# Margin copies image by image, taps over five strips, fewer waits and an earlier normalisation in a two-layer window-attention kernel

## The diff under test

SyncE copies the three margins of an image as soon as its four strips are stored, one image at a time in the strip loop; the loads that need them wait for their count. The five early tap loads go out one for each of five strips of layer 2 (from strip 36). At the start of phase B the load of strip 1 is issued ahead of the store of the last pair of images. In the steady strips (`steady`: an MLP strip and a next strip both exist) TensorE and VectorE leave out waits that another wait, or the order of the work, already covers; `scores` asks for one of the three freed banks and not for all. T2A0 and T2C0 swap banks. VectorE normalises the second half of z2 ahead of the score chain of group 2, and GpSimd repeats its columns ahead of `base_second`. In the opening body VectorE takes the statistics of strip 1 behind both halves of `front_lo`.

```diff
@@ -794,7 +794,7 @@
         END = Ring(["OT1", "OT2", "OT3", "P0", "P1", "P2", "T2A1", "T2C1"], 3, {})
         PAIRS = [(0, 2), (2, 1), (3, 1), (4, 1), (5, 1), (6, 1)]
         LPAIRS = [(0, 2), (2, 2), (4, 2), (6, 1)]
-        T2_USES = [("T2A0", 1), ("T2C0", 0)]
+        T2_USES = [("T2A0", 0), ("T2C0", 1)]
         G_USES = [(f"G{g}", n) for g, n in enumerate((2, 1, 0, 2, 1, 0, 1, 2, 0, 1))]
         L_USES = [("L0", 2), ("L1", 0), ("L2", 1), ("L3", 2)]
         W_USES = [(f"W{n}", n % 2) for n in range(len(PAIRS))]
@@ -872,6 +872,8 @@
         def hi2(i, n):
 
             return 4 * i + n
+
+        TAPS_AT = NS + 4
 
         block = ctx.enter_context(nc.Block())
 
@@ -918,50 +920,51 @@
                         sp.dma_start(dram(ys, off, [[DIM, SHIFT], [YW * DIM, ST], [1, DIM]]),
                                      view(yz, yy * W + W - SHIFT, SHIFT, 0, [[DIM, ST], [1, DIM]])).then_inc(s_yz, 16)
 
-            def repeat_margins(b0, nb):
+            def repeat_margins(b):
 
                 img, row = HP * HP * DIM, HP * DIM
-                for b in range(b0, b0 + nb):
-                    sp.dma_start(dram(xs1, b * img + W * DIM, [[row, H], [1, SHIFT * DIM]]),
-                                 dram(xs1, b * img, [[row, H], [1, SHIFT * DIM]])).then_inc(s_dup, 16)
-                    sp.dma_start(dram(xs1, b * img + H * row, [[row, SHIFT], [1, W * DIM]]),
-                                 dram(xs1, b * img, [[row, SHIFT], [1, W * DIM]])).then_inc(s_dup, 16)
-                    sp.dma_start(dram(xs1, b * img + H * row + W * DIM, [[row, SHIFT], [1, SHIFT * DIM]]),
-                                 dram(xs1, b * img, [[row, SHIFT], [1, SHIFT * DIM]])).then_inc(s_dup, 16)
+                sp.dma_start(dram(xs1, b * img + W * DIM, [[row, H], [1, SHIFT * DIM]]),
+                             dram(xs1, b * img, [[row, H], [1, SHIFT * DIM]])).then_inc(s_dup, 16)
+                sp.dma_start(dram(xs1, b * img + H * row, [[row, SHIFT], [1, W * DIM]]),
+                             dram(xs1, b * img, [[row, SHIFT], [1, W * DIM]])).then_inc(s_dup, 16)
+                sp.dma_start(dram(xs1, b * img + H * row + W * DIM, [[row, SHIFT], [1, SHIFT * DIM]]),
+                             dram(xs1, b * img, [[row, SHIFT], [1, SHIFT * DIM]])).then_inc(s_dup, 16)
 
             def body(i, la, lm, ahead=None):
 
                 if ahead is not None:
                     sp.wait_ge(s_norm[0], i + 2)
+                    if i == NS - 2:
+                        sp.wait_ge(s_dup, 48 * (B - 1))
+                    if i == 2 * NS - SPI - 2:
+                        sp.wait_ge(s_dup, 48 * B)
                     load(xa, s_xa, i + 2, ahead)
+                image, row = divmod(i - 1, SPI)
+                if row == 0 and 1 <= image <= B:
+                    sp.wait_ge(s_xo, 32 * SPI * image)
+                    repeat_margins(image - 1)
+                if TAPS_AT <= i < TAPS_AT + TAPS_EARLY:
+                    n = i - TAPS_AT
+                    late.load_taps(sp, n, late.tok, n * PIECE, late.s_taps)
                 if lm is not None:
                     sp.wait_ge(*m_freed(i, lm, "W5"))
                     store(i - 1, lm)
-                if la is not None and not (isinstance(i, int) and i == 2 * NS - 1):
+                if la is not None and i < 2 * NS - 1:
                     sp.wait_ge(*a_freed(i, "P2"))
-                    nxt = 1 if (isinstance(i, int) and i == NS - 1) or la == 1 else 0
-                    load(xr, s_xr, i + 1, nxt)
+                    load(xr, s_xr, i + 1, 1 if i >= NS - 1 else 0)
 
             load(xr, s_xr, 0, 0)
-            late.store_pair(sp, B // 2 - 1, late.tok, late.s_store)
             sp.wait_ge(s_norm[0], 1)
             load(xa, s_xa, 1, 0)
+            late.store_pair(sp, B // 2 - 1, late.tok, late.s_store)
             body(0, 0, None, 0)
             body(1, 0, 0, 0)
             sp.wait_ge(late.s_store, 16 * WIN * 2)
             for i in range(2, NS - 2):
                 body(i, 0, 0, 0)
-            sp.wait_ge(s_xo, 32 * (NS - 3))
-            repeat_margins(0, B - 1)
-            sp.wait_ge(s_dup, 48 * (B - 1))
-            for n in range(TAPS_EARLY):
-                late.load_taps(sp, n, late.tok, n * PIECE, late.s_taps)
             body(NS - 2, 0, 0, 1)
             body(NS - 1, 0, 0, 1)
             body(NS, 1, 0, 1)
-            sp.wait_ge(s_xo, 32 * NS)
-            repeat_margins(B - 1, 1)
-            sp.wait_ge(s_dup, 48 * B)
             for i in range(NS + 1, 2 * NS - 2):
                 body(i, 1, 1, 1)
             sp.wait_ge(s_yz, 64 * SPI)
@@ -1055,11 +1058,10 @@
                     power(0)
                     turned_rest(0)
                     power(1)
+                    turned_rest(1)
                     if la == 1:
                         pool.wait_ge(*m_freed(i, lm, "L3" if lm == 1 else "W5"))
                         base_second(i, 0, *HALF[0])
-                    turned_rest(1)
-                    if la == 1:
                         base_second(i, 1, *HALF[1])
                 if la == 0:
                     base_first()
@@ -1250,6 +1252,7 @@
 
             def body(i, la, lm, ln, more=True):
                 m = i - 1
+                steady = lm is not None and ln is not None
 
                 def front_lo(hf):
                     t0, nt = HALF[hf]
@@ -1274,7 +1277,8 @@
                         bottom = (n_ % SPI) // (SPI - 1)
                         off = bottom * (2 * HEADS * GK) + (1 + (j == NG - 1)) * HEADS * GK
                         tab = view(keep.tabs, 0, QP, off, [[SX, 2], [1, SX]])
-                    reach(dve, s_ssub, n - 1)
+                    if not steady:
+                        reach(dve, s_ssub, n - 1)
                     v.tensor_tensor(view(sc, 0, QP, 0, [[SX, 2], [1, SX]]), view(so, 0, QP, 0, [[512, 2], [1, SX]]), tab,
                                     ALU.add).then_inc(s_sadd, 1)
 
@@ -1287,14 +1291,16 @@
                     n = n_ * NG + j + 1
                     s3 = sc[:].rearrange("q (g k) -> q g k", k=WT)
                     dve.wait_ge(s_smax, n)
-                    reach(dve, s_exp, n - 2)
+                    if not steady:
+                        reach(dve, s_exp, n - 2)
                     v.tensor_tensor(sm[j % 2][:].rearrange("q (g k) -> q g k", k=WT), s3,
                                     view(mx, 0, QP, 0, [[1, 2 * HEADS], [0, WT]]), ALU.subtract).then_inc(s_ssub, 1)
 
                 def outputs(j):
 
                     n = i * NG + j + 1
-                    dve.wait_ge(s_of, n)
+                    if not steady:
+                        dve.wait_ge(s_of, n)
                     if j < 2 or ln is not None:
                         dve.wait_ge(s_sfull, n + 2)
                     v.reciprocal(view(rd, 0, QP, 0, [[HEADS, 2], [1, HEADS]]),
@@ -1385,13 +1391,12 @@
                     clear_rest()
                 if lm is not None:
                     t_lo(0)
+                    dve.wait_ge(s_pow, 2 * m + 2)
+                    normalise(1, z2, x1, *HALF[1])
                 if la is not None:
                     scores_biased(2, i, la)
                     scores_max(2, i)
                     scores_less_max(2, i)
-                if lm is not None:
-                    dve.wait_ge(s_pow, 2 * m + 2)
-                    normalise(1, z2, x1, *HALF[1])
                 if lm == 1:
                     reach(dve, *linear_freed(i))
                     v.reciprocal(std[:], rs[1][:]).then_inc(s_std, 1)
@@ -1409,7 +1414,7 @@
                 if lm == 1:
                     for n in range(len(LPAIRS)):
                         linear_out(n)
-                if more:
+                if more and la is not None:
                     xa_stats(i + 2)
                 if ln is not None:
                     front_lo(0)
@@ -1417,6 +1422,8 @@
                     outputs_lo(1)
                 if ln is not None:
                     front_lo(1)
+                if la is None and lm is None:
+                    xa_stats(1)
                 if lm is not None:
                     mlp_out(0)
                 if more:
@@ -1468,11 +1475,12 @@
         def _(pe):
             mm, tr = nc.tensor.matmul, nc.tensor.transpose
 
-            def turn(z, hf, bank_of, room, full, name):
+            def turn(z, hf, bank_of, room, full, name, freed_already=()):
                 t0, nt = HALF[hf]
                 for part, f0, rows in (("A", 0, 128), ("C", 128, CR)):
                     use = f"{name}{part}{hf}"
-                    reach(pe, *room(use))
+                    if use not in freed_already:
+                        reach(pe, *room(use))
                     for t in range(nt):
                         c = (t0 + t) * ZW + f0
                         last = tr(bank_of(use)[0:rows, t * TT:(t + 1) * TT], z[:, c:c + rows], keep.ident[0:TT, 0:TT])
@@ -1494,16 +1504,18 @@
                     last.then_inc(m_full(i, lm, use)[0], 1)
 
                 def front_turned(hf):
```

(60 more changed lines are left out.)

## The computation

```python
x2 = relu(x)
sub = conv(x2.reshape(B * C, 1, H, W), f_ana)            # 9 filters, 9x9
x3 = concat([x_trans, x2], axis=1).transpose(0, 2, 3, 1)  # B, 56, 56, 160
for i, (shift, mask) in enumerate(zip((0, 3), (None, MASK1))):
    x3 = _swin_block(x3, shift, mask, ...)
x3 = x3 @ linw + linb
y_trans = conv(ti, f_syn); yc = concat([y_trans, y]); return conv1x1(yc, convw) + convb

def _swin_block(x, shift, mask, ...):
    sc = x
    x = _ln(x, ln1g, ln1b)
    if shift:
        x = roll(x, (-shift, -shift), axis=(1, 2))
    q, k, v = heads(windows(x, 7) @ qkvw + qkvb)          # 5 heads of 32, windows of 49
    attn = softmax(q @ k.T * HEAD_DIM ** -0.5 + bias[None] (+ mask))
    out = (attn @ v) @ projw + projb
    x = sc + roll_back(window_reverse(out))
    h = _ln(x, ln2g, ln2b)
    return x + gelu(h @ w1 + b1) @ w2 + b2
```

## Baseline

| | |
|---|---|
| median of 3 runs | 3029.84 us (3028.69 to 3030.91) |
| profiled execution, its own time | 3028.59 us |
| its span in the trace | 3027.0 us |
| PE busy | 2913.7 us (96%) |
| PE weight loads busy | 2714.5 us (90%) |
| DVE busy | 2223.8 us (73%) |
| ACT busy | 1726.8 us (57%) |
| POOL busy | 815.3 us (27%) |

### One profiled run, no edit

The page is one execution under the profiler, slowest core; times in us unless marked ns, Lnnn a source line. Parts: engine busy times, 40 slices in busy tenths (PEclk is TensorE's granted clock), DMA queues, the critical chain, the costliest instruction groups (busy, mean ns, idle before and its releaser), DMA issues. The chain is left out here.

```text
span 3027.0 us, 96380 instructions
## 1 busy us (share of the span) xinstructions
PE 2913.7 (96%) x39898; PEld 2714.5 (90%) x39898; DVE 2223.8 (73%) x6736; ACT 1726.8 (57%) x4076; POOL 815.3 (27%) x1470
## 2 busy tenths in 40 slices
PE   8869999999999999996999999999999999999799
PEld 6669999999999999996999999999999999999799
DVE  5667777777877777775877877787878787787522
ACT  6446666666666666664656555655566555655321
POOL 8222222222222222222223232232223222322111
PEclk9969999999999999998999999999999999999899
DMA  6421111111111111113111111111111111112284
GB/s 144 147 72 31 33 42 42 42 42 42 42 42 42 42 42 35 32 39 96 38 29 43 43 42 22 43 42 43 29 36 42 43 36 29 43 43 45 55 137 80
DMA packets 210780, 152.38 MB, mean 50 GB/s; under 512 B 15954, under 2 KB 205205, under 8 KB 210331
## 3 DMA queue, kind: packets, MB, share of 16 engines
q1 hardware_dynamic: 207619, 142.41, 20.6%
q10 hardware_dynamic: 1008, 3.44, 0.5%
q0 software_dynamic: 1728, 0.48, 0.1%
HBM read 95.64 MB, written 52.50 MB: 49 GB/s over the span
## 5 line engine op out<-in xcount | busy, mean ns | idle before, releaser
L1597 PE MATMUL rm<-w,ht 128*112 128x160 f32 x4480 | 677.3, 300 | 0.5 <-issue 0.5
L1597 PEld LDWEIGHTS rm<-w,ht 128*112 128x112 f32 x4480 | 620.5, 177 | 12.3 <-issue 0.6
L1048 POOL TENSOR_TENSOR rs<-ln_tmp,mhalf 112x4 f32<-112x4 f32 (+1 forms) x128 | 119.0, 930 | 997.0 <-DVE ln_tmp L1231 997.0
L1146 ACT ACTIVATE ht<-rm 128x336 f32<-128x336 f32 (+1 forms) x448 | 216.5, 491 | 124.5 <-PE rm L147 124.4
L1122 ACT ACTIVATE pt<-pt_ps 113x490 f32<-113x490 f32 x256 | 149.5, 584 | 209.7 <-PE pt_ps L1547 209.7
L1089 ACT ACTIVATE qm<-ra,qpair 128x400 f32<-128x400 f32 x256 | 138.2, 591 | 214.1 <-PE ra L147 214.1
L1002 POOL TENSOR_TENSOR z<-z,one 112x448 f32<-112x448 f32 (+2 forms) x192 | 131.7, 686 | 415.3 <-DVE z L1235 415.3
L1478 PE MATMUL ra<-ident,z 112*128 112x112 f32 (+1 forms) x1280 | 160.4, 265 | 57.5 <-DVE z1t_lo L1261 32.0
L1117 ACT ACTIVATE pr<-sm 113x490 f32<-113x490 f32 x256 | 159.5, 623 | 88.6 <-DVE sm L1291 87.7
L1332 DVE TENSOR_TENSOR ot_lo<-ra,ot_hi 128x98 fp32r<-128x98 f32 x512 | 109.2, 255 | 128.4 <-ACT ot_rest L1129 118.4
L1478 PEld LDWEIGHTS ra<-ident,z 112*128 112x128 f32 (+1 forms) x1280 | 134.2, 136 | 74.4 <-POOL z L1002 37.4
(11 more groups left out here) (276 smaller groups left out, 9210.0 us busy)
## 6 DMA issues: line engine op xcount, KB each, us to landing
xa<-xs SPq DMA_DIRECT2D x128, 245.0 KB
xr<-xs SPq DMA_DIRECT2D x128, 245.0 KB
xs<-xo SPq DMA_DIRECT2D x64, 245.0 KB
ys<-yz SPq DMA_DIRECT2D x64, 245.0 KB
c_y<-ys SPq DMA_DIRECT2D x36, 260.0 KB
xs<-a_tok SPq DMA_DIRECT2D x14, 560.0 KB, 6.5
xs<-tok_late SPq DMA_DIRECT2D x14, 560.0 KB, 6.3
a_nat<-in_x ACTq DMA_DIRECT2D x7, 480.0 KB, 6.1
```

The lines of the kernel that those rows point to most:

```text
L1146: act_(ht[:, f * SN + t0 * TT:f * SN + (t0 + nt) * TT], bank_m(i, lm, use)[:, 0:nt * TT], ACT.Gelu_apprx_tanh).then_inc(m_freed(i, lm, use ...
L1597: last = mm(bank_m(i, lm, use)[0:TT, t * DIM:(t + 1) * DIM], ht[:, c:c + TT], keep.w["w2", lm][:, f * DIM:(f + 1) * DIM], start=(f == 0), ...
```

## A guess before measuring

The prediction took TensorE's pace to bound both attention layers, so only idle time of TensorE or its sequencer could be won. 24 + 18 + 33 + 7 = 82 us, so 2948 us; range 2915 to 2985 us.

## On the chip

The edit saved 2.6% of the run time.

The changed kernel takes 2950.14 us (median of 4 runs, 2948.36 to 2952.52) against 3030.38 us for the one before on the same chip (4 runs, the three of the table of before and one more): the ratio is 0.9736, 95% interval 0.9719 to 0.9753. That is 80.2 us less.

What follows compares the result with a forecast made beforehand.

Steps and rivals of the forecast that it cites:

- The change of layers: Layer 2's first load goes out with normal lead, so TensorE's 22.71 us wait and a low clock vanish: about 24 us.
- The dropped waits: Three fewer waits ahead of scores save 0.18 us twice a strip, 22 us; with other groups' 11 us, together 33 us.
- the other groups that lose waits: Outputs, transposes and MLP products gain 0.15 to 0.2 us a strip from dropped waits: 11 us.
- The second half of z2: In layer 2 its transposes wait 0.51 us a strip for GpSimd, first computing residual base; reordering wins about 18 us.
- The start: Strip 1's load precedes a 4 MB store and VectorE's turned halves no longer wait for it: some 7 of 9.3 us.
- The prediction's rival: Earlier normalisation delays VectorE's score chain; TensorE waits 1.5 us in each of 62 strips: 3040 us; unlikely, slower 0.02.

Runs made afterwards that it cites:

- e2: Changed kernel with waits put back ahead of the four score groups only (5, 3, 4 and 5): 2980.61 us.
- e1: Changed kernel with every dropped wait of TensorE and VectorE put back except those of the score groups: 2950.32 us.
- e4: Changed kernel with GpSimd's order put back, first part of the residual base ahead of the copy of z2's second half: 2954.79 us.
- e5: Changed kernel with the margins of the first seven images copied together again, right ahead of layer 2's first load: 2963.78 us.
- e6: Changed kernel with all 20 tap loads issued together right ahead of layer 2's first load, margins still image by image: 2957.06 us.

## Looking back

### Why the prediction held, and where a step of it did not

**The change of layers, put at 24 us: 24.9 us measured, by the reason given.** In the kernel before, SyncE issued the margins of seven images (16 us), waited for them, issued twenty tap loads (9.4 us), and only then the load of layer 2's first strip. SyncE issues these one behind another, and in the changed kernel that load is issued about 11 us before VectorE takes its data (at 1349.60 and 1360.30 us). With the margins put back together alone, the time was 2963.78 us and TensorE waited 12.08 us; with the taps put back together alone, 2957.06 us and 3.78 us; in the changed kernel, at 2950.14 us, it does not wait. Both parts of the change were needed, the margins the larger one.

**The dropped waits, put at 33 us: 25 us, all of it at one place.** The prediction read from the trace that five waits ahead of the scores cost 0.18 us more than two, twice a strip. That was right, and the size a little low: each of these two places gave 0.20 us, over 62 strips 25 us. It then added 0.15 to 0.2 us a strip for the other groups that lose waits, 11 us. That step failed. With all the other waits put back (1,983 instructions more, 20 a strip on TensorE and 12 on VectorE) the kernel took 2950.32 us against 2950.14 us, and a strip was the same to 0.005 us. With waits put back ahead of the scores only (558 instructions more; 5, 3, 4 and 5 waits ahead of the four groups of a strip, where the kernel before had 5, 2, 5 and 2) it took 2980.61 us. The difference is where the waits stand. Behind the 40 outputs, which start 0.012 us apart in the mean, one instruction with up to two met waits costs nothing, two cost 0.07 us, three 0.17 us (medians of the traces of before, of the changed kernel and of e2), and such instructions start 0.11 us apart on TensorE's sequencer. The slack there is 0.04 us, an estimate from these times. How much slack the other places have was not measured; e1 shows only that the waits put back there cost nothing. The prediction took a cost measured at one place and spread a part of it over others, with no line of the trace that showed a gap there.

**The second half of z2, put at 18 us: 21.7 us, but not by the reason given.** The prediction said that the transposes waited for GpSimd because GpSimd first computed a part of the residual base. The trace of before had it otherwise: GpSimd had ended the base and then stood idle 1.43 us for VectorE. VectorE was late because a subtraction over two SBUF tensors, which stood ahead of the normalisation, took 1.45 us beside GpSimd's base, where it takes 0.67 us alone; in layer 1, with the same order on VectorE and no base at that moment, there was no wait. With GpSimd's old order put back alone the kernel took 2954.79 us, and with VectorE's old order put back alone 2956.29 us: either half of the change brings most of the 0.70 us a strip (0.55 and 0.58), and only both bring all. The size was low as well because the 0.51 us of idle time that the profile gives ahead of these transposes leave out what lies under the recorded end of the last matmul; start to start the loss was 0.70 us.

Beside GpSimd's base the subtraction went from 0.67 to 1.45 us (before) and three `tensor_scalar` from 0.91 to 2.69 us (e4), and in the changed kernel the base's own second operation from 1.56 to 1.87 us beside the subtraction. The reduction and the addition that reads PSUM too stayed at 0.67 us beside the base. What sets these two apart from the others, no run here tests.

**The start, put at 7 us: 6.2 us.** TensorE's wait for VectorE's copies of the turned halves fell from 9.3 to 2.1 us. The change both moves the load of strip 1 ahead of a 4 MB store and lets VectorE take that strip's statistics behind these copies. Before, VectorE stood idle 5.60 us for the load and spent 1.68 us on the statistics ahead of the copies; now the copies do not need the load, so VectorE's order by itself can account for the 7.2 us of this wait. The load went out only 2.0 us earlier, counted from the end of phase A. What its place adds stays open, as no run takes the two apart.

**The prediction's rival, a late score chain that makes TensorE wait 1.5 us a strip: it did not come.** VectorE does the chain of group 2 behind the normalisation and no wait of TensorE for it appears in a steady strip.

**The sum.** 24 + 18 + 33 + 7 = 82 us were forecast, 24.9 + 21.7 + 25 + 6.2 = 77.8 us were found in the traces and 80.2 us in the medians. The forecast of 2948 us lies 2.1 us from the 2950.14 us partly by luck, because one term was 8 us too large and another 3.7 us too small. The main cause of the 80 us is thus three things of about the same size: the queue ahead of one load (24.9 us), the waits between outputs and scores (25 us), and VectorE's lateness in layer 2 (21.7 us).

### What to carry to other kernels

- Count matmuls in a window, or time a strip start to start, when an engine reads 99.8% busy; in these traces idle time below the length of one recorded matmul, 0.20 us or more, is hidden under it. Here 1% of layer 1 was found that way.
- Here a met wait was worth dropping only behind the 40 outputs, which start 0.012 us apart, and there only from the third on (0.07 us for three or four, 0.17 us for five). Elsewhere 20 instructions of waits a strip on TensorE and 12 on VectorE cost nothing. And before an engine's order is blamed for a wait, see whether it stood idle itself, and for whom.
- Here bulk copies ahead of a load on the same queue cost time, 15.2 us for the margins alone and 6.9 us for the taps alone, where the load otherwise went out 11 us before its data were taken; spread so that each falls into one strip, as in the changed kernel, they left TensorE no wait at the change of layers or in a steady strip.

### What the runs showed of the hardware

- Ahead of the scores one or two met waits are one instruction of TensorE's sequencer, recorded at 51 ns and starting 0.11 us from the next (before, e2). From outputs to scores it took 0.480 us with up to two waits, 0.549 us with three or four (e2) and 0.654 to 0.655 us with five (before, e2): the fourth wait was free once the third was there, the fifth cost 0.11 us.
- Two kinds of VectorE's elementwise work more than doubled beside a GpSimd operation on SBUF (one subtraction 0.67 to 1.45 us in the kernel before, three normalisations 0.91 to 2.69 us in e4), and the one that is hit changed with the order. It can be GpSimd, too: 1.87 us in place of 1.56 us in the changed kernel.
- After each of the three gaps at the change of layers (22.9 us before, 12.2 us in e5, 3.9 us in e6) TensorE restarted at a granted clock of 0.50. In the kernel before (windows across the change of layers):

```profile
1390.00:1400.00 10.00, 0.00 (x0) 0.00 (x0) 0.00 (x0) 0.00 (x0) 0.00 (x0) 0.50 0.87 231
1400.00:1410.00 10.00, 6.61 (x34) 6.21 (x35) 7.32 (x24) 3.48 (x7) 4.06 (x11) 0.65 0.00 1
1410.00:1420.00 10.00, 9.95 (x224) 9.17 (x223) 6.84 (x20) 5.10 (x18) 0.00 (x0) 1.00 0.01 3
```

The clock records of the eight traces hold two values, 0.50 and 1.00. At 0.50 the first transposes behind the gap start 0.19 to 0.24 us apart and not 0.10. The low clock cost 2.0 us behind the 22.9 us gap, but 3.0 us behind the gaps of 12.2 and 3.9 us. The trace's clock records show the same: the granted clock was back at 1.00 3.6 us after the restart behind the longest gap, and 6.3 and 6.1 us after it behind the two shorter ones, so here a short gap was not cheaper than a long one.
